# Second layer normalisation moved from VectorE to ScalarE, with its offset made on GpSimd

## The chip, the cores and the metric

The kernel runs on one core of a Trainium2 chip, and the metric is device time in microseconds (us). Five engines matter: TensorE (PE in the profile, its weight loads PEld), VectorE (DVE), ScalarE (ACT), GpSimd (POOL) and the queue that issues transfers (SP). Each works through its own instructions in order, and engines wait for one another by semaphores: an engine that waits holds up all that stands behind the wait in its own queue.

## The reference, cut to what matters

A decoder layer on x of 128 x 64 tokens with 128 features: self-attention with 16 heads, cross-attention on a context, and a routed feed-forward part with 8 experts. Each part reads a normalised x and adds its result to x.

```
def _layernorm(x, axis=-1, eps=1e-05):
    m = jnp.mean(x, axis=axis, keepdims=True)
    v = jnp.var(x, axis=axis, keepdims=True)
    return (x - m) / jnp.sqrt(v + eps)
...
x = x + _L0_attn_ref(_layernorm(x, axis=-1), ...)
x = x + _L0_xattn_ref(ctx_1024, _layernorm(x, axis=-1), ...)
x = x + _L0_ffn_ref(_layernorm(x, axis=-1), ...)
```

The change touches the normalisation ahead of the two attentions: (x - m) times the inverse deviation, for each token. The third normalisation, in the router, is left as it is.

## The kernel before

Tokens lie on the 128 partitions, so x is 64 tiles of 128 x 128 in `x_all`. Four tiles make a block: 16 blocks of self-attention (b = 0 to 15), then the same 16 of cross-attention (b = 16 to 31), in one pipelined program, `attention`. A block is worked off in two steps, h = 0 and h = 1, of two tiles each (t = 0 and t = 1); n counts the steps. After the attentions come `router` and `experts`, which the change leaves alone.

For each tile of a step: PE makes the scores of all heads (`scores`, L442), DVE adds the bias (`add_bias`, L713) and takes the largest score of each row (`maximum`, L718), POOL subtracts it (`subtract_max`, L861), ACT takes the exponential (`exponential`, L596), PE transposes (`transpose_probs`, L455), ACT copies that out of PSUM (`evacuate_probs`, L601), PE multiplies with the values (L468). DVE divides by the sums (`normalise_out`, L722 and L724), PE transposes once more (L477), ACT copies (`evacuate_out`, L606), PE projects (`project_out`, L483), and DVE adds the result to x (`residual`, L731).

Beside it each block is made ready two blocks ahead. DVE takes mean and variance of block b+3 (`statistics`, L662 and L669, into `mv`) in step h = 1; POOL makes the inverse deviation (`inverse_deviation`, L817 and L820, into `rstd`) in the same step, ahead of the step's first `subtract_max`. DVE normalises block b+2 into `xn` (`normalise`, L676, four instructions of one tile) in step h = 0, between the first `add_bias` and the `residual`; its order in that step is add_bias, normalise, residual, maximum, add_bias, maximum, normalise_out. PE transposes `xn` in step h = 1 (L386), ACT copies it to `xT` (L562). The projections of block b+1 run in the present block: q in h = 0 (L402, copied by ACT at L582 or L580), k in h = 0 (copied at L575 in the self half, L573 in the cross half), v in h = 1 (L426, L591). POOL spreads k (`spread_k`, L826, four instructions) in h = 1, ahead of `inverse_deviation`, and adds the output bias to x (`add_out_bias`, L845) at the end of h = 1. In the cross half POOL also makes the mask (L835, L839) in h = 0.

ACT's order in step h = 0 is: exponential of the step before (t = 1), q copy, two copies of L601, k copy, exponential (t = 0), two copies of L601, the copy L606. Every order is written out by hand in the functions named `body`, and no scheduler changes it.

Of the kernel before, what the change touches and what calls it, by code (L numbers as in the profile page):

```python
# [6 lines left out]
ACT = mybir.ActivationFunctionType  # L7
# [8 lines left out]
P = 128  # L16
# [5 lines left out]
BLOCK = 4  # L22
# [106 lines left out]
def attention(nc, a, x_all, cst, w1, w2, s_we, empty, mean3, rstd3):  # L129
    ctx = ExitStack()  # L130
    with ctx:
# [41 lines left out]
        nil = sb("nil", [P, BLOCK])  # L173
        rstd = [sb(f"rstd{i}", [P, BLOCK]) for i in range(2)]
        stats3 = sb("stats3", [P, BLOCK, 6])
        mv3 = sb("mv3", [P, BLOCK, 2])
# [49 lines left out]
        s_rstd = sem("s_rstd")  # L226
        s_ln = sem("s_ln")
        s_xT = sem("s_xT")
        s_xTe = sem("s_xTe")
# [320 lines left out]
        def _(act):  # L550
# [3 lines left out]
            def cross_bias_terms():  # L554
# [3 lines left out]
                act.activation(sc[:, 0:1], scal[:, 2:3], ACT.Exp).then_inc(s_xba, 1)  # L558

            def evacuate_x(b):  # L560
                act.wait_ge(s_xT, b + 1)
                act.activation(xT[:, :, :], front_ps[:, :, :], ACT.Copy).then_inc(s_xTe, 1)  # L562
# [41 lines left out]
            def evacuate_out(n):  # L604
                act.wait_ge(s_oT, n + 1)
                act.activation(oT[:, :, :], oT_ps, ACT.Copy).then_inc(s_oTe, 1)  # L606

            evacuate_x(0)
            evacuate_k(0, 0)
            act.wait_ge(s_qb, 1)  # L610
            evacuate_q(0, 0, 0, probT_ps[:, 0:BLOCK, :])
            act.wait_ge(s_vz, 6)
            evacuate_v(0, 0, probT_ps[:, BLOCK:2 * BLOCK, :])
            evacuate_x(1)
            cross_bias_terms()

            def body(block0, att, first):
                for n, u, b in steps(block0):
# [11 lines left out]
                    if h == 0 and near is not None:  # L630
                        evacuate_k(b + 1, near)
                    if h == 1 and far is not None:
                        evacuate_x(b + 2)
# [14 lines left out]
        def _(dve):  # L648
# [10 lines left out]

            def statistics(b, par, att):  # L660
                for t in range(BLOCK):
                    dve.bn_stats(stats[:, t, :], x_tile(b * BLOCK + t, att)).then_inc(s_bn, 1)  # L662
                dve.wait_ge(s_bn, BLOCK * (b + 1))
                if not isinstance(b, int) or b >= 2:
                    dve.wait_ge(s_rstd, b - 1)
                    dve.wait_ge(s_ln, b - 1)
                    passed(dve, s_passed_v)
                for t in range(BLOCK):
                    ins = dve.bn_aggr(mv[par][:, t, :], stats[:, t, :])  # L669
                ins.then_inc(s_stat, 1)  # L670

            def normalise(b, par, att):
                dve.wait_ge(s_rstd, b + 1)
                after(dve, s_xT, b)
                for t in range(BLOCK):
                    ins = dve.scalar_tensor_tensor(out=xn[:, t, :], in0=x_tile(b * BLOCK + t, att),  # L676
                                                   scalar=mv[par][:, t, 0:1],
                                                   in1=rstd[par][:, t:t + 1].to_broadcast([P, D]),
                                                   op0=ALU.subtract, op1=ALU.mult)
                ins.then_inc(s_ln, 1)  # L680

# [70 lines left out]
            statistics(0, 0, 0)  # L752
            normalise(0, 0, 0)
            dve.wait_ge(s_x[1], 16)
            statistics(1, 1, 0)
            normalise(1, 1, 0)
            dve.wait_ge(s_bcol, 16)
# [12 lines left out]
            def body(block0, att, first):  # L770
                for n, u, b in steps(block0):
# [8 lines left out]
                    add_bias(n, h, 0, b, par, att)  # L780
                    if h == 0 and far is not None:
                        normalise(b + 2, par, far)
                    if not (first and u < 2):
# [18 lines left out]
        def _(pool):  # L802
# [10 lines left out]
            def inverse_deviation(b, par):  # L813
# [5 lines left out]
                after(pool, s_ln, b - 1)  # L819
                pool.tensor_tensor(rstd[par][:, :], vareps[:, :], mhalf[:, :], ALU.pow).then_inc(s_rstd, 1)  # L820

            def spread_k(b, par):
# [796 lines left out]
```

## Time and profile before

| | us |
|---|---|
| median of 3 runs | 904.45 (904.03 to 907.36) |
| the profiled execution | 904.66 |
| its span in the trace | 902.7 |
| DVE busy | 673.6 (75%) |
| PE busy | 624.6 (69%) |
| POOL busy | 581.3 (64%) |
| ACT busy | 504.5 (56%) |

The shares are of the whole span. The attentions take about the first 592 us of it, the router and the experts the rest. How to read the rows below: a row of the timeline has its start, its duration, engine, line, what it writes and reads, how many instructions are merged into it (x4), and in brackets how long the engine sat idle before it and whose end released it.

### The profile page before, as it was taken

What the parts mean: (1) busy time and instruction counts of PE and PEld (TensorE: products, weight loads), DVE (VectorE), ACT (ScalarE), POOL (GpSimd) and SP (SyncE); (2) the same over time, 40 slices, a digit from 0 to 9 for tenths busy, and PEclk for the clock granted to TensorE, in tenths of its full rate; (3) what the DMA queues carried; (4) which work ended last, traced back from release to release, by engine and by line L of the source; (5) the groups of instructions that cost most, each with busy time, mean ns of one, the idle gap of its engine ahead of it and who ended that gap; (6) DMA issues with size and microseconds to landing.
All of it is one profiled execution on the core that took longest, in us unless ns stands there. A gap on an engine that the chain in (4) does not pass through costs nothing. (4 is left out here: it accounts for less than half of the span.)

```text
span 902.7 us, 34400 instructions
## 1 busy us (share of the span) xinstructions
PE 624.6 (69%) x13129; PEld 463.0 (51%) x13129; DVE 673.6 (75%) x1760; ACT 504.5 (56%) x1017; POOL 581.3 (64%) x578
## 2 busy tenths in 40 slices
PE   7769898988988888888878888778102000079991
PEld 3557666666666666566656666533001000068881
DVE  6768989989997889888888887676996422256761
ACT  4547777777776666666766677536000234255650
POOL 5838788787886778878888788600000577637775
PEclk9989999999999999999999999879555555579996
DMA  8960000000001000000000030000000222245550
GB/s 237 319 164 6 0 0 0 0 0 0 0 2 27 16 18 16 14 25 15 13 13 24 14 95 2 3 1 0 0 0 0 75 102 104 94 122 159 162 146 23
DMA packets 50487, 45.41 MB, mean 50 GB/s; under 512 B 13209, under 2 KB 45411, under 8 KB 50428
## 3 DMA queue, kind: packets, MB, share of 16 engines
q1 hardware_dynamic: 45052, 31.94, 13.1%
q0 software_dynamic: 5376, 12.66, 4.0%
q8 instruction: 39, 0.64, 0.3%
q14 instruction: 20, 0.16, 0.1%
HBM read 22.41 MB, written 22.68 MB: 50 GB/s over the span
## 5 line engine op out<-in xcount | busy, mean ns | idle before, releaser
L861 POOL TENSOR_TENSOR logit<-logit,top 128x1024 f32<-128x1024 f32 x128 | 243.0, 1902 | 115.5 <-DVE top L718 115.3
L601 ACT ACTIVATE probT<-probT_ps 128x512 f32<-128x512 f32 x256 | 139.3, 595 | 80.0 <-PE probT_ps L455 79.2
L455 PE MATMUL probT_ps<-cst,logit 128*128 128x128 f32 x1024 | 141.0, 282 | 41.3 <-ACT logit L596 40.2
L596 ACT ACTIVATE logit<-logit 128x1024 f32<-128x1024 f32 x128 | 135.9, 1062 | 47.6 <-POOL logit L861 46.3
L718 DVE TENSOR_REDUCE top<-logit 128x16 f32<-128x1024 f32 x128 | 155.7, 1217 | 2.2
L455 PEld LDWEIGHTS probT_ps<-cst,logit 128*128 128x128 f32 x1024 | 112.4, 142 | 77.3 <-issue 62.3
L1061 POOL DMA_INDIRECT slots<-record,slot_of x64 | 61.7, 964 | 128.6 <-DVE record L1347 109.3
L468 PEld LDWEIGHTS out_ps<-v_bd,probT 128*32 128x32 f32 x8192 | 83.6, 111 | 59.2 <-issue 43.2
L468 PE MATMUL out_ps<-v_bd,probT 128*32 128x18 f32 x8192 | 96.8, 187 | 17.2 <-issue 8.3
L1441 POOL DMA_INDIRECT out<-res,token x72 | 71.3, 990 | 38.0 <-DVE res L1544 20.0
L1457 PE MATMUL f_xT_ps<-cst,f_record 128*128 128x128 f32 x72 | 21.7, 302 | 102.9 <-DMA f_record<-slots 102.5
L826 POOL TENSOR_SCALAR k_bd<-k_sb,cst 128x512 f32<-128x512 f32 x128 | 86.6, 695 | 2.3 <-issue 0.9
L1110 ACT ACTIVATE record<-x_all 128x128 f32 (+1 forms) x64 | 19.7, 307 | 115.8 <-DMA slots<-record,slot_of 115.8
L442 PE MATMUL score_ps<-k_bd,q_sb 32*64 32x256 f32 x2048 | 75.5, 390 | 12.2 <-issue 8.0
L713 DVE TENSOR_TENSOR logit<-score_ps,cst 128x1024 f32<-128x1024 f32 x64 | 77.5, 1212 | 5.6 <-PE score_ps L442 5.0
L713 DVE TENSOR_TENSOR logit<-score_ps,mbias 128x1024 f32<-128x1024 f32 x64 | 77.4, 1210 | 1.6 <-issue 1.4
L676 DVE SCALAR_TENSOR_TENSOR xn<-x_all,mv,rstd 128x128 f32<-128x128 f32 x128 | 71.0, 613 | 3.2 <-POOL rstd L820 3.2
L731 DVE TENSOR_TENSOR x_all<-x_all,out_ps 128x256 f32 (+1 forms) x64 | 26.9, 421 | 57.1 <-PE out_ps L483 56.2
L1457 PEld LDWEIGHTS f_xT_ps<-cst,f_record 128*128 128x128 f32 x72 | 10.5, 145 | 108.3 <-DMA f_record<-slots 107.2
L442 PEld LDWEIGHTS score_ps<-k_bd,q_sb 32*64 32x64 f32 x2048 | 44.7, 132 | 20.5 <-issue 15.9
L402 PE MATMUL front_ps<-xT,w_in 128*128 128x512 f32 x94 | 51.6, 630 | 2.4 <-ACT q_sb L582 1.6
L591 ACT ACTIVATE v_bd<-front_ps 64x256 f32<-64x256 f32 x124 | 49.3, 398 | 1.4 <-PE front_ps L426 0.3
(197 smaller groups left out, 1191.3 us busy)
## 6 DMA issues: line engine op xcount, KB each, us to landing
slots<-empty SPq DMA_DIRECT2D x1, 9288.0 KB, 38.0
f_record<-slots SPq DMA_DIRECT2D x72, 129.0 KB
ctx_in<-in_ctx SPq DMA_DIRECT2D x16, 256.0 KB, 2.8
w<-in_L_ffn_W SPq DMA_DIRECT2D x16, 128.0 KB, 2.5
out<-res,token POOLq DMA_INDIRECT x72
slots<-record,slot_of POOLq DMA_INDIRECT x64, 2.6
cst<-in_cst SPq DMA_DIRECT2D x1, 924.0 KB, 7.5
x_all<-in_x SPq DMA_DIRECT2D x2, 256.0 KB, 3.7
```

The costliest lines, as they stand in the source:

```text
L442: mm = pe.matmul(score_ps[64 * s:64 * s + 64, g, t, :, :], q_sb[par][CG * g:CG * g + CG, 2 * h + t, 64 * s:64 * s + 64], k_bd[par][CG * g: ...
L455: mm = pe.transpose(probT_ps[:, m, :], logit[2 * w + t][:, 2 * m:2 * m + 2, :], ident)
L468: mm = pe.matmul(o_ps[CG * g:CG * g + CG, t, m, :], probT[t][:, m, CG * g:CG * g + CG], v_bd[par][:, 2 * (2 * h + t) + g // 2, m], start=T ...
L596: act.activation(logit[2 * w + t][:, :, :], logit[2 * w + t][:, :, :], ACT.Exp).then_inc(s_prob, 1)
L601: act.activation(probT[t][:, 4 * half:4 * half + 4, :], probT_ps[:, 4 * half:4 * half + 4, :], ACT.Copy).then_inc(s_pTe, 1)
L676: ins = dve.scalar_tensor_tensor(out=xn[:, t, :], in0=x_tile(b * BLOCK + t, att), scalar=mv[par][:, t, 0:1], in1=rstd[par][:, t:t + 1].to_ ...
L713: dve.tensor_tensor(logit[2 * w + t][:, :, :].rearrange("p (g h) k -> p g h k", g=4), score_ps[:, :, t, :, :], bias.unsqueeze(1).unsqueeze ...
L718: dve.tensor_reduce(top[2 * w + t][:, :], logit[2 * w + t][:, :, :], AX.X, ALU.max).then_inc(s_top, 1)
L826: ins = pool.tensor_scalar(k_bd[par][:, :, h, :], k_sb[:, :].rearrange("p (t k) -> p t k", k=SEQ), cst[:, C_HEAD + h:C_HEAD + h + 1], 1.0, ...
L861: pool.tensor_tensor(logit[2 * w + t][:, :, :], logit[2 * w + t][:, :, :], top[2 * w + t][:, :].unsqueeze(2).to_broadcast([P, HEADS, SEQ]) ...
L1061: pool.indirect_dma_start(a["slots"], bass.IndirectOffsetOnAxis(ap=slot_of[u][:, :].bitcast(U32), axis=0), record[u][:, :], None).then_inc ...
L1441: pool.indirect_dma_start(a["out"], bass.IndirectOffsetOnAxis(ap=token[u][:, :].bitcast(U32), axis=0), res[u][:, :], None, bounds_check=TO ...
```

## The change

`normalise` goes from DVE's program to ACT's. It computes rstd * x + shift with ACT's per-partition scale and offset, so POOL makes shift = 0 - mean * rstd in two more instructions on 128 x 4 elements behind the inverse deviation, each behind a wait on the one before. On ACT the four instructions stand behind the k copy and ahead of the exponential of step h = 0; at the start those of block 0 come first, and those of block 1 behind the v copy of block 0. DVE keeps the statistics.

```
+            def normalise(b, par, att):
+                act.wait_ge(s_shift, b + 1)
+                after(act, s_xT, b)
+                for t in range(BLOCK):
+                    at = tiles(b * BLOCK + t, 1, att)
+                    ins = act.activation(xn[:, t, :], x_all[:, at, :].rearrange("p o d -> p (o d)"), ACT.Identity,
+                                         bias=shift[par][:, t:t + 1], scale=rstd[par][:, t:t + 1])
+                ins.then_inc(s_ln, 1)
...
+            normalise(0, 0, 0)
             evacuate_x(0)
...
             evacuate_v(0, 0, probT_ps[:, BLOCK:2 * BLOCK, :])
+            normalise(1, 1, 0)
             evacuate_x(1)
...
                         evacuate_k(b + 1, near)
+                    if h == 0 and far is not None:
+                        normalise(b + 2, par, far)
                     if h == 1 and far is not None:
                         evacuate_x(b + 2)
                     exponential(n, h, 0)
...
             def statistics(b, par, att):
+                after(dve, s_stat, b)
...
-                    dve.wait_ge(s_rstd, b - 1)
+                    dve.wait_ge(s_shift, b - 1)
                     dve.wait_ge(s_ln, b - 1)
...
-            def normalise(b, par, att):
-                dve.wait_ge(s_rstd, b + 1)
-                after(dve, s_xT, b)
-                for t in range(BLOCK):
-                    ins = dve.scalar_tensor_tensor(out=xn[:, t, :], in0=x_tile(b * BLOCK + t, att),
-                                                   scalar=mv[par][:, t, 0:1],
-                                                   in1=rstd[par][:, t:t + 1].to_broadcast([P, D]),
-                                                   op0=ALU.subtract, op1=ALU.mult)
-                ins.then_inc(s_ln, 1)
...
                     add_bias(n, h, 0, b, par, att)
-                    if h == 0 and far is not None:
-                        normalise(b + 2, par, far)
...
                 pool.tensor_tensor(rstd[par][:, :], vareps[:, :], mhalf[:, :], ALU.pow).then_inc(s_rstd, 1)
+                pool.wait_ge(s_rstd, b + 1)
+                pool.tensor_tensor(scaled[:, :], mv[par][:, :, 0], rstd[par][:, :], ALU.mult).then_inc(s_scaled, 1)
+                pool.wait_ge(s_scaled, b + 1)
+                pool.tensor_tensor(shift[par][:, :], nil[:, :], scaled[:, :], ALU.subtract).then_inc(s_shift, 1)
```

On ACT, in step h = 0 of block 1 (written out ahead of the loop), there stood before:

```order
L582 ACTIVATE q_sb0<-front_ps,q_bias 128x512
L601 ACTIVATE probT1<-probT_ps 128x512 x2
L575 ACTIVATE k_sb<-front_ps,b_col 128x512
L596 ACTIVATE logit0<-logit0 128x1024
L601 ACTIVATE probT0<-probT_ps 128x512 x2
L606 ACTIVATE oT<-out_ps 128x256
```

And in the changed kernel, whose line numbers are higher by 13 there (L609 is the exponential, L614 and L619 the copies, L588 the k copy):

```order
L595 ACTIVATE q_sb0<-front_ps,q_bias 128x512
L614 ACTIVATE probT1<-probT_ps 128x512 x2
L588 ACTIVATE k_sb<-front_ps,b_col 128x512
L569 ACTIVATE xn<-x_all,shift1,rstd1 128x128 x4
L609 ACTIVATE logit0<-logit0 128x1024
L614 ACTIVATE probT0<-probT_ps 128x512 x2
L619 ACTIVATE oT<-out_ps 128x256
```

Four instructions have come between the k copy and the exponential of the first tile; the rest of the order stands.

On POOL, in step h = 1 of the same block, before (`top` holds the row maxima, `vareps` the variance plus epsilon):

```order
L861 TENSOR_TENSOR logit1<-logit1,top1 128x1024
L826 TENSOR_SCALAR k_bd0<-k_sb,cst 128x8x64 x4
L817 TENSOR_SCALAR vareps<-mv0 128x4
L820 TENSOR_TENSOR rstd0<-vareps,mhalf 128x4
L861 TENSOR_TENSOR logit2<-logit2,top2 128x1024
L861 TENSOR_TENSOR logit3<-logit3,top3 128x1024
```

And in the changed kernel:

```order
L869 TENSOR_TENSOR logit1<-logit1,top1 128x1024
L834 TENSOR_SCALAR k_bd0<-k_sb,cst 128x8x64 x4
L821 TENSOR_SCALAR vareps<-mv0 128x4
L824 TENSOR_TENSOR rstd0<-vareps,mhalf 128x4
L826 TENSOR_TENSOR scaled<-mv0,rstd0 128x4
L828 TENSOR_TENSOR shift0<-nil,scaled 128x4
L869 TENSOR_TENSOR logit2<-logit2,top2 128x1024
L869 TENSOR_TENSOR logit3<-logit3,top3 128x1024
```

The two instructions for the offset stand between the inverse deviation and the subtraction of the maxima of step h = 1.

## Rows read from the trace of the kernel before

**Rows 1.** Windows: us, then busy us of each engine, granted clock, DMA.

```profile
30.00:60.00 30.00, 20.06 (x396) 15.49 (x392) 18.65 (x39) 14.44 (x25) 15.93 (x14) 0.83 0.94 261
60.00:330.00 270.00, 238.10 (x6117) 176.91 (x6116) 238.10 (x430) 196.49 (x344) 207.29 (x182) 1.00 0.03 8
350.00:620.00 270.00, 225.74 (x5152) 159.19 (x5152) 225.33 (x491) 174.42 (x310) 191.33 (x201) 0.97 0.07 18
```

**Rows 2.** Timeline of DVE in one block of the self half.

```profile
173.47 2.14 DVE L676 SCALAR_TENSOR_TENSOR xn<-x_all,mv,rstd 128x128 f32<-128x128 f32 x4
175.96 0.42 DVE L731 TENSOR_TENSOR x_all<-x_all,out_ps 128x256 f32 x1 [0.35 <-PE out_ps L483]
...
184.09 1.21 DVE L718 TENSOR_REDUCE top<-logit 128x16 f32<-128x1024 f32 x1
```

**Rows 3.** Timeline of POOL in the same block of the self half.

```profile
169.80 3.77 POOL L861 TENSOR_TENSOR logit<-logit,top 128x1024 f32<-128x1024 f32 x2
...
179.98 1.90 POOL L861 TENSOR_TENSOR logit<-logit,top 128x1024 f32<-128x1024 f32 x1 [0.48 <-DVE top L718]
181.97 2.69 POOL L826 TENSOR_SCALAR k_bd<-k_sb,cst 128x512 f32<-128x512 f32 x4
...
185.03 1.02 POOL L820 TENSOR_TENSOR rstd<-vareps,mhalf 128x4 f32<-128x4 f32 x1
186.02 3.76 POOL L861 TENSOR_TENSOR logit<-logit,top 128x1024 f32<-128x1024 f32 x2
```

**Rows 4.** Timeline of ACT, then of PE, in the same block.

```profile
178.90 0.69 ACT L575 ACTIVATE k_sb<-front_ps,b_col 128x512 f32<-128x512 f32 x1 [1.08 <-PE front_ps L402]
179.53 1.06 ACT L596 ACTIVATE logit<-logit 128x1024 f32<-128x1024 f32 x1
...
180.71 1.09 PE L455 MATMUL probT_ps<-cst,logit 128*128 128x128 f32 x8
```

**Rows 5.** Timeline of POOL in one block of the cross half.

```profile
313.01 1.90 POOL L861 TENSOR_TENSOR logit<-logit,top 128x1024 f32<-128x1024 f32 x1 [4.29 <-DVE top L718]
...
318.07 2.70 POOL L826 TENSOR_SCALAR k_bd<-k_sb,cst 128x512 f32<-128x512 f32 x4
...
322.12 3.94 POOL L861 TENSOR_TENSOR logit<-logit,top 128x1024 f32<-128x1024 f32 x2
```

**Rows 6.** Timeline of DVE, ACT and PE in that block.

```profile
311.38 0.42 DVE L731 TENSOR_TENSOR x_all<-x_all,out_ps 128x256 f32<-128x256 f32 x1 [1.98 <-PE out_ps L483]
...
314.23 0.60 ACT L573 ACTIVATE k_sb<-front_ps 128x512 f32<-128x512 f32 x1 [1.39 <-PE front_ps L402]
...
316.87 1.09 PE L455 MATMUL probT_ps<-cst,logit 128*128 128x128 f32 x8
...
320.47 1.21 DVE L718 TENSOR_REDUCE top<-logit 128x16 f32<-128x1024 f32 x1
```

**Rows 7.** Timeline of ACT in the router: two copies of one tile.

```profile
630.32 0.29 ACT L1110 ACTIVATE record<-x_all 128x128 f32<-128x128 f32 x1
630.52 0.29 ACT L1110 ACTIVATE record<-r_xn 128x128 f32<-128x128 f32 x1
```

**Rows 8.** Timeline of POOL, a later block of the cross half.

```profile
342.53 0.20 POOL L852 TENSOR_TENSOR mean<-mv,nil 128x4 f32 x1
342.82 0.19 POOL L854 TENSOR_SCALAR vareps<-mv 128x4 f32<-128x4 f32 x1
343.19 1.01 POOL L856 TENSOR_TENSOR rstd<-vareps,mhalf 128x4 f32 x1 [0.17 <-POOL vareps L854]
```

**Rows 9.** All instructions of L676: ns min/median/max, first and last start.

```profile
L676 DVE SCALAR_TENSOR_TENSOR xn<-x_all,mv,rstd x128: 336/344/1475, 7.1 to 533.3; 128x128 f32<-128x128 f32 x128
```

**Rows 10.** Timeline of the start: ACT's second xT copy, then two waits of PE.

```profile
14.42 0.60 ACT L562 ACTIVATE xT<-front_ps 128x512 f32<-128x512 f32 x1
...
41.97 0.67 PE L442 MATMUL score_ps<-k_bd,q_sb 32*64 32x256 f32 x10 [3.12 <-issue]
...
54.76 0.84 PE L468 MATMUL out_ps<-v_bd,probT 128*32 128x18 f32 x46 [5.15 <-issue]
```

More of the change, by code:

```diff
@@ L174, in attention @@
         rstd = [sb(f"rstd{i}", [P, BLOCK]) for i in range(2)]
+        scaled = sb("scaled", [P, BLOCK])
+        shift = [sb(f"shift{i}", [P, BLOCK]) for i in range(2)]
         stats3 = sb("stats3", [P, BLOCK, 6])
@@ L227, in attention @@
         s_ln = sem("s_ln")
+        s_scaled = sem("s_scaled")
+        s_shift = sem("s_shift")
         s_xT = sem("s_xT")
@@ L752, in _ @@
             statistics(0, 0, 0)
-            normalise(0, 0, 0)
             dve.wait_ge(s_x[1], 16)
             statistics(1, 1, 0)
-            normalise(1, 1, 0)
             dve.wait_ge(s_bcol, 16)
```

## The prediction, made before the changed kernel ran

> **What bounds the kernel now.** I read first the windows, to see which engine could be the limit. From 60 to 330 us, the self half, PE and DVE are each busy 238.1 of 270 us, POOL 207 and ACT 196 [rows 1]. So no engine is full, and the shares alone can't say whether taking work from DVE shortens anything. The order of events in one block does, so I read the timelines of single blocks next, from one first `subtract_max` of step h = 1 to the next.
>
> In the self half a block takes 186.02 - 169.80 = 16.22 us [rows 3]. Look at what ended last ahead of the second of these: POOL starts a subtraction at 179.98, and from there it does not stop: subtraction, spreading of k from 181.97 to 184.66, variance, inverse deviation from 185.03, and at 186.02 the subtraction [rows 3]. The row maximum which that subtraction needs was done by DVE at 184.09 + 1.21 = 185.30 [rows 2], 0.72 earlier. POOL's queue is the later of two routes here. The second route is nearly as long: the exponential of step h = 0 starts at 179.53, ends at 180.59, PE transposes from 180.71 [rows 4], and over ACT's copies, PE's output projection and DVE's `residual` it leads to the maximum at 184.09. With 0.08 from the end of a maximum to POOL, its slack against POOL's route is 186.02 - 185.38 = 0.64 us.
>
> Where is DVE's normalisation in this? Four instructions, 2.14 us from 173.47; then DVE sits idle 0.35 us ahead of `residual`, released by PE [rows 2]. In the cross half it is idle 1.98 us there [rows 6]. So the normalisation already ends before what stands behind it can start.
>
> In the cross half a block takes some 18.5 us, and POOL runs without a stop from 313.01 to the subtraction at 322.12 [rows 5]; the maximum for it is done at 320.47 + 1.21 = 321.68 [rows 6].
>
> **The change, part by part.** *Off DVE:* 2.14 us in each block leave DVE, and I count them as 0, because `residual` is released by PE and not by DVE. What was covered by PE's wait merely becomes a longer wait: 0.35 + 2.14 = 2.5 us. No instruction of PE, ACT or POOL that is late on either route waits for it, since `xn` is used only a step later. The added wait of `statistics` is on its own aggregate of the block before, long done: 0.
>
> *Onto POOL:* two instructions on 128 x 4 elements between the inverse deviation and the subtraction, each behind a wait on the one before. Such an instruction (L852) has 0.20 us and the next starts 0.29 after it; with a wait on a predecessor, 0.37 passed from L854 to L856 [rows 8]. Bounds: 2 x 0.29 = 0.58; or, with a wait of 0.18 behind the inverse deviation and another behind the product, 1.02 + 0.18 + 0.38 + 0.29 - 0.99 = 0.88. I take **0.7**, between the two as I saw waits of both lengths. Queued behind it are the subtraction of step h = 1, and so ACT's exponential and PE's transposes.
>
> *Onto ACT:* four instructions of 128 columns with two per-partition operands. A copy of 128 columns takes 0.29 and the next starts 0.20 later, so they overlap by 0.09 [rows 7]. A per-partition operand shows in the k copies: 0.69 with an offset column [rows 4], 0.60 without [rows 6], so 0.09 more. No row has two such operands. Bounds: no more than the plain copy, 0.20 each and 0.8 for four; or 0.29 + 2 x 0.10 without any overlap, 0.49 each and 1.96. I take 0.20 + 2 x 0.09 = 0.39 each, as the second operand is of the same kind as the first: **1.56 us** for four.
>
> The Trainium skill (ScalarE: Activation LUTs, What ACT_TABLE_LOAD costs) gives 186 ns plus 0.833 ns a column, about 93 ns for each pointer operand and 93 ns of overlap. As an estimate by that page it would be 4 x 0.386 = 1.54 us, and the sum would stay as it is to within 0.3 us. The same page's Rules for kernel authors say that adds and multiplies belong on VectorE rather than ScalarE.
>
> These 1.56 us stand between the k copy and the exponential of step h = 0, and everything of ACT behind them is queued. *Self half:* k copy at 178.90, next possible start 0.60 later, the four until 181.06; exponential until 182.12, PE 0.12 later at 182.24 in place of 180.71: 1.53 later. The maximum moves to 185.62, ends at 186.83, POOL could start at 186.91: **0.89** later than 186.02. POOL's own route gives 186.02 + 0.7 = 186.72. The later one counts, not the sum: 0.89 a block. *Cross half:* k copy at 314.23, next start 0.51 later, the four until 316.30, exponential until 317.36, PE at 317.48 in place of 316.87 [rows 6]: 0.61 later. The maximum ends at 322.29, POOL could start at 322.37; POOL's route gives 322.12 + 0.7 = 322.82. There POOL counts: **0.7** a block.
>
> *How many blocks.* Block 15 already makes a mask on POOL, so it belongs to POOL's kind. Self kind: blocks 3 to 14, 12 x 0.89 = 10.7. POOL kind: blocks 15 to 28 (block 28 is the last with an inverse deviation), 14 x 0.7 = 9.8. Block 2, behind a wait of PE, and block 29, with the ACT part alone: 0.7 + 0.5 = 1.2.
>
> *The start.* Block 1 is now normalised by ACT behind the v copy, after which the xT copy came at once at 14.42 [rows 10]. Four instructions and PE's transposes come in between: 1.56 + about 0.9 (estimated as one 0.6 copy's worth of PE work and two hand-overs) = 2.5 later, and block 0's own pieces may bring it to 4.5. But up to 55 us PE has waits of 3.12 and 5.15 us that no other engine ends [rows 10], while the DMA share is 0.94 [rows 1]; if these end at a fixed time, they swallow all of it. Bounds 0 and 4.5, taken **2**.
>
> Sum: 10.7 + 9.8 + 1.2 + 2 = 23.7. The profiled execution took 904.66 us (span 902.7, and 1.96 around it), which is 0.2 above the median, so both serve: 904.66 + 23.7 = **928.4 us**. Router and experts are unchanged and simply start later.
>
> **The rivals.** *ACT's work hides, POOL's doesn't.* If an instruction costs near its lower bound (four in 0.8 to 1.2 us), the ACT route in the self half stays below POOL's: 26 blocks x 0.7 = 18.2, with 0.7 for block 2 and 2 at the start 20.9: 925.6 us. It lies in my range.
>
> *DVE is the bound after all: faster.* For it: DVE is as busy as PE, 238.1 of 270 [rows 1], and the place is the queue ahead of `residual`. If the idle 0.35 there is an artefact and `residual` was in truth held by the normalisation, then 2.14 - 0.7 (POOL's new link) = 1.4 a block come free over 26 blocks: 36 us, about 868. It decides if DVE frees `residual` later than PE does in the old kernel. Against it: two halves show idle time released by PE, 0.35 and 1.98, and the second is not near. L676 takes 336 ns at least and 1475 at most [rows 9], so something else slows it, and that leaves with it. The Trainium skill (GPSIMD Engine Reference, Specifications) says that GpSimd shares its SBUF interfaces with VectorE, with contention for VectorE instructions with two SBUF inputs, which L676 is; by that rule POOL too could gain from its going.
>
> *Nothing measurable.* Both additions fall into idle time that I misjudged, ACT's 1.08 ahead of the k copy [rows 4] and POOL's 0.48 [rows 3]. But both idle times lie ahead of the additions, in order, and can't take them in. 905 us.
>
> *Both additions in full, or a lower clock.* If the routes add up (a block passes both once), it is 0.89 + 0.7 in the self half and 1.3 in the cross half: 12 x 1.6 + 14 x 1.3 + 3.2 = 41, 945 us. PE now waits 1.5 us ahead of its transposes in each self block; if the granted clock then falls from 1.00 to the 0.83 of the window 30 to 60 [rows 1], the 238 us of PE work there become 287, and it ends near 975.
>
> **How the numbers follow.** Forecast 0.63, ACT hidden 0.14, slower than both 0.10 (routes adding 0.06, clock 0.04), nothing measurable 0.05, faster 0.08. A measurement of this kernel can tell about 0.5% from no change. The lower bounds together (0.58 for 26 blocks, start 0, 0.6 for the rest) give 15.7, or 920; the upper ones (1.29 for the self blocks with 1.96 on ACT, 0.88 for the others, start 4.5, 1.5) give 33.8, or 938. Widened to the case in which the routes add up, the range is **916 to 945**; 0.13 lies below it and 0.04 above. Slower by over 0.5%: 0.87; within: 0.05; faster: 0.08.
>
> **What would show it.** Right: POOL's subtraction of step h = 1 some 0.7 behind the end of the inverse deviation; self blocks of 17.1 us and cross blocks of 19.2; four ACT instructions 0.39 apart that end where the exponential starts; DVE idle 2 to 2.5 us longer ahead of `residual`; in the self half that subtraction released by DVE's maximum, in the cross half following POOL's own work. Wrong: a self block of 16.9 (ACT hidden); idle time on DVE that does not grow, with shorter blocks (DVE the bound); a granted clock under 1.00 between 60 and 330 us; a first self block not later at 70 us would put the start at 0.

## The result: 2.6% slower, in the later of two routes in each half

The changed kernel takes **929.56 us** (median of 5 runs, 925.2 to 930.23) against 904.45 us before; the ratio is **1.0256**, 95% interval 1.0231 to 1.0282. The prediction was 928.4 us, with a range of 916 to 945. The profiled execution took 925.2 us, the lowest of the five: its mean granted TensorE clock is 0.888, that of the four others 0.877 to 0.881. Its span is 923.3 us against 902.7, so the traces have 20.6 us to explain; the 4 us between it and the other runs go with the clock, and the trace can't place them.

First the page's line of busy time and the windows of the changed kernel (us, then busy us of PE, PEld, DVE, ACT and POOL, granted clock, DMA share, GB/s), which answer to [rows 1]:

```profile
PE 624.3 (68%) x13129; PEld 461.2 (50%) x13129; DVE 606.9 (66%) x1632; ACT 551.4 (60%) x1145; POOL 592.4 (64%) x642
```

```profile
30.00:60.00 30.00, 22.99 (x564) 17.72 (x563) 17.51 (x29) 19.44 (x36) 20.78 (x23) 0.89 0.95 268
60.00:330.00 270.00, 227.53 (x5872) 168.23 (x5869) 198.40 (x346) 209.07 (x387) 201.87 (x201) 1.00 0.03 7
350.00:620.00 270.00, 214.90 (x5348) 157.84 (x5333) 192.31 (x418) 187.79 (x345) 207.61 (x237) 0.99 0.08 20
```

DVE lost 66.7 us of work (673.6 to 606.9), ACT gained 46.9, POOL 11.1, and in the self half no engine is busy more than 228 of 270 us: everybody waits more. The clock is 1.00 there, as before.

**Where the 20.6 us are.** POOL's variance instruction comes once a block at the same place in both programs, so the differences between its starts measure the blocks. Timeline of POOL, that instruction alone, at the borders of the two halves, before and then after:

```profile
70.73 0.20 POOL L817 TENSOR_SCALAR vareps<-mv 128x4 f32<-128x4 f32 x1
...
265.45 0.19 POOL L817 TENSOR_SCALAR vareps<-mv 128x4 f32<-128x4 f32 x1
...
525.14 0.19 POOL L817 TENSOR_SCALAR vareps<-mv 128x4 f32<-128x4 f32 x1
```

```profile
73.78 0.19 POOL L821 TENSOR_SCALAR vareps<-mv 128x4 f32<-128x4 f32 x1
...
279.03 0.19 POOL L821 TENSOR_SCALAR vareps<-mv 128x4 f32<-128x4 f32 x1
...
546.43 0.19 POOL L821 TENSOR_SCALAR vareps<-mv 128x4 f32<-128x4 f32 x1
```

| stretch | before | after | more | predicted |
|---|---|---|---|---|
| start and block 2 | 70.73 | 73.78 | 3.05 | 2 + 0.7 |
| 12 self blocks | 194.72 | 205.25 | 10.53, 0.88 each | 12 x 0.89 = 10.7 |
| 14 cross blocks | 259.69 | 267.40 | 7.71, 0.55 each | 14 x 0.7 = 9.8 |
| from there to the end of the span | 377.56 | 376.87 | -0.69 | 0.5 |
| span | 902.7 | 923.3 | 20.6 | 23.7 |

The last stretch was to grow by 0.5 us and shrank by 0.69: up to the router's first transposes by 0.34 (70.49 to 70.15), and in the router and the experts by 0.35. What shortened it stays open.

**One self block after.** Timeline of POOL, which answers to [rows 3]:

```profile
189.13 1.90 POOL L869 TENSOR_TENSOR logit<-logit,top 128x1024 f32<-128x1024 f32 x1 [0.48 <-DVE top L726]
191.13 2.69 POOL L834 TENSOR_SCALAR k_bd<-k_sb,cst 128x512 f32<-128x512 f32 x4
193.91 0.19 POOL L821 TENSOR_SCALAR vareps<-mv 128x4 f32<-128x4 f32 x1
194.18 1.02 POOL L824 TENSOR_TENSOR rstd<-vareps,mhalf 128x4 f32<-128x4 f32 x1
195.28 0.20 POOL L826 TENSOR_TENSOR scaled<-mv,rstd 128x4 f32<-128x4 f32 x1
195.56 0.20 POOL L828 TENSOR_TENSOR shift<-nil,scaled 128x4 f32<-128x4 f32 x1
```

One block earlier the same six end with this subtraction:

```profile
178.96 1.90 POOL L869 TENSOR_TENSOR logit<-logit,top 128x1024 f32<-128x1024 f32 x1 [0.38 <-DVE top L726]
```

Before, POOL went from the inverse deviation into the subtraction without a stop; now it sits idle 0.38 us behind the offset, released by DVE's maximum. The route over ACT has become the later one. Timeline of ACT, then PE, then DVE in that block, which answer to [rows 4] and [rows 2]:

```profile
188.05 0.69 ACT L588 ACTIVATE k_sb<-front_ps,b_col 128x512 f32<-128x512 f32 x1 [1.08 <-PE front_ps L406]
188.64 1.63 ACT L569 ACTIVATE xn<-x_all,shift,rstd 128x128 f32 x4
190.18 1.04 ACT L609 ACTIVATE logit<-logit 128x1024 f32<-128x1024 f32 x1
...
191.35 1.09 PE L459 MATMUL probT_ps<-cst,logit 128*128 128x128 f32 x8 [1.48 <-ACT logit L609]
...
185.12 0.42 DVE L739 TENSOR_TENSOR x_all<-x_all,out_ps 128x256 f32 x1 [1.89 <-PE out_ps L487]
...
194.38 0.42 DVE L739 TENSOR_TENSOR x_all<-x_all,out_ps 128x256 f32 x1 [2.16 <-PE out_ps L487]
194.72 1.21 DVE L726 TENSOR_REDUCE top<-logit 128x16 f32<-128x1024 f32 x1
```

From the k copy to the exponential it is 190.18 - 188.05 = 2.13 us, where it was 0.63 [rows 4]: 1.50 more. PE waits 1.48 us ahead of its transposes for it, and DVE 2.16 us ahead of the residual of h = 1. In h = 0, where the normalisation stood, DVE's idle time ahead of the residual grew from 0.35 to 1.89.

**One cross block after.** Timeline of POOL, then DVE, which answer to [rows 5] and [rows 6]:

```profile
328.25 1.90 POOL L869 TENSOR_TENSOR logit<-logit,top 128x1024 f32<-128x1024 f32 x1 [4.22 <-DVE top L726]
...
336.36 1.02 POOL L824 TENSOR_TENSOR rstd<-vareps,mhalf 128x4 f32<-128x4 f32 x1
337.45 0.20 POOL L826 TENSOR_TENSOR scaled<-mv,rstd 128x4 f32<-128x4 f32 x1
337.73 0.20 POOL L828 TENSOR_TENSOR shift<-nil,scaled 128x4 f32<-128x4 f32 x1
337.88 3.90 POOL L869 TENSOR_TENSOR logit<-logit,top 128x1024 f32<-128x1024 f32 x2
...
326.62 0.42 DVE L739 TENSOR_TENSOR x_all<-x_all,out_ps 128x256 f32<-128x256 f32 x1 [3.95 <-PE out_ps L487]
...
336.20 1.21 DVE L726 TENSOR_REDUCE top<-logit 128x16 f32<-128x1024 f32 x1
```

Here POOL still goes on without a stop, and the maximum is done at 336.20 + 1.21 = 337.41, ahead of 337.88. From inverse deviation to subtraction it is 1.52 us where it was 186.02 - 185.03 = 0.99 [rows 3]: POOL's new link is 0.53 us long. DVE's idle time ahead of the residual of h = 0 grew here from 1.98 [rows 6] to 3.95.

**All instructions.** Groups of the lines view (count, busy us and mean ns, idle time ahead and its releaser), two of the changed kernel, then the residual before:

```profile
L569 ACT ACTIVATE xn<-x_all,shift,rstd 128x128 f32 (+1 forms) x128 | 52.4, 481 | 0.5 <-POOL shift L828 0.4
...
L739 DVE TENSOR_TENSOR x_all<-x_all,out_ps 128x256 f32 (+1 forms) x64 | 27.0, 421 | 138.6 <-PE out_ps L487 138.6
...
L731 DVE TENSOR_TENSOR x_all<-x_all,out_ps 128x256 f32 (+1 forms) x64 | 26.9, 421 | 57.1 <-PE out_ps L483 56.2
```

DVE's residual waits 138.6 us in all, for PE; before it waited 57.1. DVE gave up 66.7 us of work and got 81.5 us of waiting.

**The start.** Timeline of ACT, then PE, which answer to [rows 10]; the last row is PE's in the first experiment below, in which ACT still has nothing to normalise:

```profile
15.49 1.65 ACT L569 ACTIVATE xn<-x_all,shift,rstd 128x128 f32<-128x128 f32 x4
18.34 0.60 ACT L575 ACTIVATE xT<-front_ps 128x512 f32<-128x512 f32 x1 [1.21 <-PE front_ps L390]
...
47.49 1.14 PE L446 MATMUL score_ps<-k_bd,q_sb 32*64 32x256 f32 x10 [3.11 <-issue]
...
57.83 0.59 PE L472 MATMUL out_ps<-v_bd,probT 128*32 128x18 f32 x46 [1.76 <-issue]
...
57.81 0.84 PE L472 MATMUL out_ps<-v_bd,probT 128*32 128x18 f32 x46 [5.00 <-issue]
```

The second xT copy is 3.9 us later (14.42 before). Of PE's two waits that no engine ends the first is as long as before, the second has shrunk from 5.15 to 1.76: it took in part of the delay, and block 2 ends 3.05 us later. How much of this ACT's instructions cost isn't shown. In the first experiment below ACT's second xT copy comes at 14.58, nearly as before, and PE's wait still ends at 57.81 and block 2 still ends 3.05 us later; in the second, which only leaves work out, block 2 ends 1.08 us later.

### The profile page after: what moved, and what is told of

The parts are those of the page before. It is cut to its first block and busy times, and to the rows that moved or that the text cites. A ratio compares the mean times of both kernels' runs of the same rounds, so it can differ in the third digit from the quotient of the medians.

```text
span 923.3 us, 34523 instructions
## 1 busy us (share of the span) xinstructions
PE 624.3 (68%) x13129; PEld 461.2 (50%) x13129; DVE 606.9 (66%) x1632; ACT 551.4 (60%) x1145; POOL 592.4 (64%) x642
## 5 line engine op out<-in xcount | busy, mean ns | idle before, releaser
L614 ACT ACTIVATE probT<-probT_ps 128x512 f32<-128x512 f32 x256 | 139.1, 595 | 69.3 <-PE probT_ps L459 68.6
L609 ACT ACTIVATE logit<-logit 128x1024 f32<-128x1024 f32 x128 | 135.7, 1060 | 29.5 <-POOL logit L869 29.4
L739 DVE TENSOR_TENSOR x_all<-x_all,out_ps 128x256 f32 (+1 forms) x64 | 27.0, 421 | 138.6 <-PE out_ps L487 138.6
L472 PE MATMUL out_ps<-v_bd,probT 128*32 128x18 f32 x8192 | 95.9, 187 | 15.6 <-ACT probT L614 7.5
L569 ACT ACTIVATE xn<-x_all,shift,rstd 128x128 f32 (+1 forms) x128 | 52.4, 481 | 0.5 <-POOL shift L828 0.4
```

The source lines that it names most:

```text
L472: mm = pe.matmul(o_ps[CG * g:CG * g + CG, t, m, :], probT[t][:, m, CG * g:CG * g + CG], v_bd[par][:, 2 * (2 * h + t) + g // 2, m], start=T ...
L569: ins = act.activation(xn[:, t, :], x_all[:, at, :].rearrange("p o d -> p (o d)"), ACT.Identity, bias=shift[par][:, t:t + 1], scale=rstd[p ...
L609: act.activation(logit[2 * w + t][:, :, :], logit[2 * w + t][:, :, :], ACT.Exp).then_inc(s_prob, 1)
L614: act.activation(probT[t][:, 4 * half:4 * half + 4, :], probT_ps[:, 4 * half:4 * half + 4, :], ACT.Copy).then_inc(s_pTe, 1)
```

## Experiments

Each was timed beside the kernel before on the same chip (median 907.5 to 909.0 us there). My theory: DVE's normalisation was never on the path; ACT's four instructions lengthen one route, POOL's two another, and the later one counts. The rivals: DVE is the bound, or the routes add up. Block lengths below come, as in the table above, from POOL's variance instruction, and they are the test: the medians also hold the stretch up to the end of block 2 (70.73 us before, 71.81 to 80.45 in these runs) and the last stretch (377.56 before, 374.41 to 379.65), whose changes no theory here forecasts.

### Each part alone

POOL's offset alone, with DVE's normalisation left where it was:

```
                 pool.tensor_tensor(rstd[par][:, :], vareps[:, :], mhalf[:, :], ALU.pow).then_inc(s_rstd, 1)
+                pool.wait_ge(s_rstd, b + 1)
+                pool.tensor_tensor(scaled[:, :], mv[par][:, :, 0], rstd[par][:, :], ALU.mult).then_inc(s_scaled, 1)
+                pool.wait_ge(s_scaled, b + 1)
+                pool.tensor_tensor(shift[par][:, :], nil[:, :], scaled[:, :], ALU.subtract).then_inc(s_shift, 1)
```

> The kernel before with POOL's two instructions for the offset added and nothing else: VectorE still normalises, the offset is read by nobody. Theory (the later of two routes counts, POOL's own route is the later one before the change): each block with an inverse deviation is 0.53 us longer, which is what the changed kernel's POOL rows show from the inverse deviation to the subtraction (1.52 us in place of 0.99). 27 blocks, 14 us: 918.5 us; self blocks 16.7, cross blocks 19.1. Rival, VectorE is the bound: POOL's work hides, 904.5. Rival, routes add up: also 14 us here, but then the ACT part alone must cost no more than 0.92 - 0.53 = 0.39 a self block.

Measured: **933.33 us**, ratio 1.0297 (1.0272 to 1.0321), in ratio above the whole change, though the two intervals overlap. The link is what it should be: most self blocks of 16.71 to 16.75 and most cross blocks of 19.08 us, each 0.53 more than before. But five of the last seven measured cross blocks took 20.25 to 21.67. Timeline of PE in one of them, then the window around it (columns as above):

```profile
453.87 1.56 PE L459 MATMUL probT_ps<-cst,logit 128*128 128x128 f32 x8 [1.98 <-ACT logit L600]
...
457.93 2.08 PE L406 MATMUL front_ps<-xT,w_in 128*128 128x512 f32 x2
```

```profile
440.00:460.00 20.00, 16.78 (x378) 11.77 (x377) 16.25 (x33) 11.95 (x21) 15.54 (x18) 0.86 0.06 15
```

PE waited 1.98 us for the exponential; behind that its transposes took 1.56 us in place of 1.09 and its projection 2.08 in place of 1.13: part of this time at 1.2 GHz and not 2.4 (granted clock 0.86). The five blocks lost 104.7 - 5 x 19.08 = 9.3 us to it. That loss was not in my sum, nor were 3.05 us at the start and 2.09 in the last stretch.

DVE without the normalisation from block 2 on (the tiles of block 1 are used again, so x comes out different), and nothing put in its place:

```
                 after(dve, s_xT, b)
+                if not (isinstance(b, int) and b < 2):
+                    passed(dve, s_ln)
+                    return
```

> The kernel before without VectorE's normalisation from block 2 on (it is left out: the tiles of block 1 stay in the buffer and are used again), nothing added elsewhere. Theory: those 2.1 us a block are hidden by a wait for PE, so 904.5 us within 2, blocks of 16.2 and 18.5 us, and VectorE idle some 2.1 us longer ahead of the residual. Rival, VectorE is the bound: up to 1.8 us a block over 30 blocks, some 850 to 880 us.

Measured: **905.29 us**, ratio 0.996 (0.9943 to 0.9976); twelve self blocks take 194.77 us against 194.72, fourteen cross blocks 259.58 against 259.69. Timeline of DVE in one step h = 0:

```profile
177.08 0.42 DVE L734 TENSOR_TENSOR x_all<-x_all,out_ps 128x256 f32 x1 [2.49 <-PE out_ps L483]
```

The 0.35 us of idle time in [rows 2] has become 2.49 = 0.35 + 2.14, as the prediction had it. The median is 0.2 to 0.6% below the kernel before, for which the trace shows no shorter block; the rival in which DVE is the bound wanted 36 us, and falls.

ACT's four instructions alone, written to a spare buffer, DVE's and POOL's work as before:

```
+            def repeat(b, par, att):
+                act.wait_ge(s_rstd, b + 1)
...
+                    ins = act.activation(spare[:, t, :], x_all[:, at, :].rearrange("p o d -> p (o d)"), ACT.Identity,
+                                         bias=mv[par][:, t, 0:1], scale=rstd[par][:, t:t + 1])
...
+                    if h == 0 and far is not None:
+                        repeat(b + 2, par, far)
```

> The kernel before with ACT's four instructions added at the place where the change puts them, writing to a buffer that nobody reads (scale from the inverse deviation, offset column from the mean), and no offset on POOL; VectorE still normalises. Theory: the route over ACT's exponential is 1.56 us longer and had 0.64 of slack in the self half, so self blocks are 17.1 us (+0.92); in the cross half 0.61 later at PE against 0.36 of slack gives 18.8 (+0.25). 12 x 0.92 + 14 x 0.25 + 0 to 4 at the start: 919 to 923 us. Rival, the routes add up: 0.39 a self block and 0 a cross block, 909 to 913.

Measured: **927.63 us**, ratio 1.0213 (1.0194 to 1.0232). Most self blocks take 17.0 to 17.2, most cross blocks 18.8 us (18.45 to 18.6 before), as expected. The median is above the 919 to 923 expected; block 2 ends 6.00 us later than before.

The changed kernel with the offset on DVE, between the first bias addition and the residual, where [rows 2] show DVE to have time:

```
+            def offset(b, par):
+                dve.wait_ge(s_rstd, b + 1)
+                dve.scalar_tensor_tensor(out=shift[par][:, :], in0=mv[par][:, :, 0], scalar=-1.0,
+                                         in1=rstd[par][:, :], op0=ALU.mult, op1=ALU.mult).then_inc(s_shift, 1)
```

> The changed kernel with the offset made by one VectorE instruction behind the first add_bias of step h = 0 in place of the two on POOL. Theory: self blocks stay at 17.1 us, as the ACT route is the later one there; cross blocks fall from 19.1 to 18.8, where the ACT route then ends. 929.5 - 14 x 0.3 = 925 us. Rival, the routes add up: 0.53 less in each of 27 blocks, 915.

Measured: **928.71 us**, ratio 1.0235 (1.0213 to 1.0258). Most self blocks 17.0 to 17.2, cross blocks mostly 18.8; the cross half takes 263.93 us, 3.5 less than in the changed kernel, as expected. Beside the changed kernel's 17.1 and 19.1 these four runs say: in the self half ACT's part alone gives the whole loss and POOL's link nothing on top of it; in the cross half ACT's part costs 0.3 and POOL's 0.53, and the changed kernel pays 0.55, not 0.8. The later route counts.

### Out of the way

ACT's normalisation in step h = 1, of block b+3, behind the xT copy, so that it isn't ahead of the exponential that made the route late:

```
                     if h == 1 and far is not None:
                         evacuate_x(b + 2)
+                    if h == 1 and att_of(b + 3, att) is not None:
+                        normalise(b + 3, 1 - par, att_of(b + 3, att))
                     exponential(n, h, 0)
```

> The changed kernel with ACT's four instructions moved from step h = 0 to step h = 1, behind the xT copy (they then make the tile of block b + 3), offset on POOL as before. Theory: ACT waits 1.1 us for POOL's subtraction there in the kernel before, and 0.53 longer with the offset on POOL, so the four hide, and POOL's route is the later one everywhere: self blocks 16.7, cross blocks 19.1, 919 to 923 us with the start. The clock: with the offset alone PE waited 1.98 us ahead of the transposes of step h = 1 in cross blocks, and in five of them the clock fell and they took 20.3 to 21.7 us; here the same wait is to be expected, so up to 10 us more, 933. Rival, ACT's instructions cost 0.92 wherever they stand: self blocks 17.1 or more.

Measured: **935.45 us**, ratio 1.0308 (1.0284 to 1.0332). It is 2 us above the upper end of what was expected. Self blocks of 16.7 us: ACT's work is hidden and POOL's link is left. Cross blocks of 19.09, and from the seventh on six of eight at 20.2 to 21.7 us, with a granted clock of 0.91 from 400 to 540 us. It is the first experiment again: the link is cheap, the clock is not.

The kernel before, with POOL's inverse deviation between the two subtractions of h = 1 and not ahead of both:

```
-                    if h == 1 and next_stats is not None:
-                        inverse_deviation(b + 3, 1 - par)
                     subtract_max(n, h, 0)
+                    if h == 1 and next_stats is not None:
+                        inverse_deviation(b + 3, 1 - par)
```

> The kernel before with POOL's inverse deviation moved by one place, behind the first subtraction of step h = 1 instead of ahead of it; VectorE normalises, nothing added. Theory: POOL's own route is the later one before, by 0.64 in the self half and 0.36 in the cross half, and becomes 1.27 shorter, so the ACT route counts: self blocks 15.6, cross blocks 18.2 where nothing else comes in. 904.5 - 12 x 0.64 - 14 x 0.36 = 892 us. In the cross half two deviations then stand between the subtractions and delay the second exponential by 1.27, which may give those 5 us back or more. Rival, PE or VectorE is the bound with 88% busy: 904.5.

Measured: **907.52 us**, ratio 0.9997 (0.998 to 1.0013). The theory missed: self blocks became longer, 16.45 us in place of the 15.6 expected, cross blocks 18.44 in place of 18.2. POOL is off the path, so what took its place? Timeline of DVE:

```profile
161.02 2.87 DVE L676 SCALAR_TENSOR_TENSOR xn<-x_all,mv,rstd 128x128 f32<-128x128 f32 x4
163.82 0.41 DVE L731 TENSOR_TENSOR x_all<-x_all,out_ps 128x256 f32 x1
```

The normalisation takes 2.87 us here, not 2.14, and no idle time is left ahead of the residual. Beside it POOL runs the second subtraction (160.04 to 161.94) and the addition of the output bias (161.90 to 163.22). So here DVE should be the bound; the next run leaves its normalisation out from block 2 on, on top of the same move (both edits shown above).

> The kernel with POOL's inverse deviation between the two subtractions of step h = 1, and VectorE's normalisation left out from block 2 on (as in the earlier run without it: the tiles of block 1 are used again). Theory: with POOL's route cut short VectorE's normalisation has become the later one ahead of the residual (it took 2.9 us there beside two instructions of POOL with two inputs, and the residual followed with no idle time), so without it self blocks fall from 16.45 to 15.7 us or less. Where POOL's route was uncut its removal changed nothing. 12 x 0.75 and cross blocks 18.3: some 893 to 897 us. Rival: something else holds the self blocks at 16.45, and nothing changes.

Measured: **892.32 us**, ratio 0.983 (0.9805 to 0.9856); self blocks 15.66 to 15.77, cross blocks 18.0. The same removal that was worth nothing in the kernel before is worth 0.75 us a self block once POOL's link is off the path.

Can DVE's normalisation stand where it hurts less? First in step h = 1, beside POOL's spreading of k:

```
                     add_bias(n, h, 0, b, par, att)
-                    if h == 0 and far is not None:
+                    if h == 1 and far is not None:
                         normalise(b + 2, par, far)
```

> A version meant to beat the kernel before: the inverse deviation between the two subtractions of step h = 1, and VectorE's normalisation kept on VectorE but moved from step h = 0 to step h = 1, between the first add_bias and the residual, where POOL spreads k with one-input instructions. Theory: it takes 1.14 us there (its time at the start, with POOL not in the way) against 0.7 us of VectorE's idle time, so the maximum of step h = 1 is 0.4 later: self blocks 15.9 to 16.1, cross blocks 18.3: 897 to 901 us, against 907 for the kernel before on this chip. Rival: POOL's spreading slows it as well, over 2 us: self blocks 17.

Measured: **922.88 us**, ratio 1.0173 (1.0132 to 1.0214); self blocks 16.8, most cross blocks 19.0 to 19.1, as its rival had it. Timeline of DVE, and of POOL:

```profile
170.42 2.05 DVE L676 SCALAR_TENSOR_TENSOR xn<-x_all,mv,rstd 128x128 f32<-128x128 f32 x4
172.39 0.41 DVE L731 TENSOR_TENSOR x_all<-x_all,out_ps 128x256 f32 x1
```

```profile
169.32 2.75 POOL L826 TENSOR_SCALAR k_bd<-k_sb,cst 128x512 f32<-128x512 f32 x4
```

Beside POOL's one-input instructions it takes 2.05 us and again leaves DVE no idle time.

Second, the other way round: DVE's work stays, and POOL's addition of the output bias moves, by a wait for the next normalisation, into POOL's idle time in h = 0:

```
             def add_out_bias(b, att, later=0):
-                pool.wait_ge(s_ln, b + 1)
+                pool.wait_ge(s_ln, b + 1 + later)
...
-                        add_out_bias(b + 1, near)
+                        add_out_bias(b + 1, near, 2 if next_stats is not None else 0)
```

> The kernel before, with VectorE keeping the normalisation. GpSimd's inverse deviation stands between the two subtractions of step h = 1, as in the run inverse_between, and its addition of the output bias (1.32 us, behind the last subtraction of h = 1) also waits for the next normalisation, so that it runs in GpSimd's idle 2.2 us and not beside the normalisation. Theory (in inverse_between the normalisation was the later route, because it took 2.87 us beside GpSimd's subtraction and addition of the bias): only some 0.9 us of the subtraction then lie beside it, it takes about 1.9 us, VectorE's residual is released by TensorE again, self blocks of 15.7 to 15.8 us and cross blocks of 18.0 to 18.1 as in the run without the normalisation: 12 x 0.75 + 14 x 0.4 = 14.6 us less than inverse_between, 892 to 895 us, faster than both kernels. Rival (the normalisation's length comes from the subtraction alone, 1.90 us with two inputs, and moving the bias changes nothing): it stays at 2.8 us, blocks stay at 16.4 and 18.4 us, 907 us. Second rival (the waiting addition now holds up GpSimd's subtraction of h = 0): self blocks of 16.5 us or more, 908 us or more.

Measured: **896.75 us**, ratio **0.9848** (0.982 to 0.9876), faster than both kernels. Timeline of DVE, then POOL:

```profile
157.50 1.86 DVE L676 SCALAR_TENSOR_TENSOR xn<-x_all,mv,rstd 128x128 f32<-128x128 f32 x4
159.37 0.42 DVE L731 TENSOR_TENSOR x_all<-x_all,out_ps 128x256 f32 x1
...
159.56 1.28 POOL L845 TENSOR_TENSOR x_all<-x_all,b_out 128x512 f32 x1 [1.14 <-DVE xn L676]
161.00 1.91 POOL L861 TENSOR_TENSOR logit<-logit,top 128x1024 f32<-128x1024 f32 x1 [0.15 <-DVE top L718]
```

The normalisation falls to 1.86 us, self blocks to 15.67 to 15.76 and most cross blocks to 18.0: the lengths of the run without any normalisation. The median is 2 us above the band that was expected; block 2 ends at 75.68 us, 4.95 later than in the kernel before.

A further move made it worse: on top of the inverse deviation between the subtractions, the final deviation of the cross half (L852 to L856) went behind the second subtraction too:

```
-                    if h == 1 and att == 1 and not (static and b < BLOCKS + 2):
-                        final_deviation(b - BLOCKS - 2)
                     subtract_max(n, h, 1)
                     if h == 1 and near is not None:
                         add_out_bias(b + 1, near)
+                    if h == 1 and att == 1 and not (static and b < BLOCKS + 2):
+                        final_deviation(b - BLOCKS - 2)
```

> As the run with the inverse deviation between the two subtractions of step h = 1, and in the cross half the deviation for the router (L852 to L856) moved from there to the end of the step, behind the output bias, where POOL waits 2.8 us. Theory: self blocks 15.6, cross blocks 18.2, 892 us; against the run without this second move it gains where two deviations between the subtractions delay the second exponential. Rival: VectorE's aggregate of the statistics for the router waits for POOL there and holds the next add_bias, cross blocks 18.6 or longer.

Measured: **926.31 us**, ratio 1.0186 (1.0159 to 1.0213): self blocks as without this edit, the first four cross blocks 17.5 to 18.1 us, and from the seventh on 20.2 to 20.7 us at a granted clock of 0.92, so that part of their length is the clock's. Timeline of DVE:

```profile
410.56 0.38 DVE L743 BATCH_NORM_AGGREGATE mv<-stats 128x2 f32<-128x6 f32 x4 [3.18 <-POOL vareps L854]
```

DVE's aggregate overwrites what the final deviation reads, and waits 3.18 us for it; the bias addition and the residual are queued behind.

### The changed kernel with POOL's link moved

```
-                    if h == 1 and next_stats is not None:
-                        inverse_deviation(b + 3, 1 - par)
                     subtract_max(n, h, 0)
+                    if h == 1 and next_stats is not None:
+                        inverse_deviation(b + 3, 1 - par)
```

> The changed kernel, with GpSimd's inverse deviation and both offset instructions moved from ahead of the first subtraction of step h = 1 to between the two subtractions. Theory (of two routes the later one counts; in the self half it is ScalarE's, in the cross half GpSimd's): self blocks stay at 17.1 us although GpSimd's link is gone there, cross blocks fall from 19.1 to the 18.8 us that ScalarE's part alone gave; 14 x 0.28 = 4 us less than the changed kernel, some 924 us. Rival (the two additions add up, or GpSimd's link is in both halves): self blocks of 16.6 and cross blocks of 18.5 us, 12 x 0.5 + 14 x 0.6 = 14 us less than the changed kernel, some 914 us.

Measured: **950.03 us**, ratio 1.0437 (1.0413 to 1.0461). Both theories missed. Most self blocks take 17.74 to 17.82, cross blocks 18.55 to 18.8 for the first four and mostly 20.1 behind them. Timeline of POOL, then ACT, in a self block:

```profile
149.57 1.90 POOL L869 TENSOR_TENSOR logit<-logit,top 128x1024 f32<-128x1024 f32 x1 [3.00 <-DVE top L726]
...
153.36 1.90 POOL L869 TENSOR_TENSOR logit<-logit,top 128x1024 f32<-128x1024 f32 x1
...
155.29 1.06 ACT L609 ACTIVATE logit<-logit 128x1024 f32<-128x1024 f32 x1 [0.56 <-POOL logit L869]
```

and of ACT in a later cross block, where the final deviation also stands between the two subtractions:

```profile
414.72 1.06 ACT L609 ACTIVATE logit<-logit 128x1024 f32<-128x1024 f32 x1 [1.89 <-POOL logit L869]
```

POOL's instructions between the two subtractions delay the second one, that delays ACT's exponential of t = 1, and this exponential stands at the head of ACT's queue for the next step h = 0: q copy, k copy, normalisation, exponential. There POOL's link and ACT's normalisation lie on one route and add. The sizes fit: against the run with the same order and no normalisation at all (self blocks of 15.66 to 15.77, later cross blocks of 18.0 us) these blocks are 2.1 us longer, and ACT's 1.54 and POOL's 0.53 make 2.07; only the first four cross blocks are longer by less, 0.5 to 1.3. Ahead of the first subtraction they lie on two routes, and the later one counts.

## Why the prediction came out right, and where it didn't

- **Work off DVE counts 0: right.** The run without the normalisation shows it, to 0.1 us over each half. One expected size was too large: DVE's idle time in h = 0 was to grow by 2 to 2.5 us, and grew by 1.54 in the self block and 1.97 in the cross block; by 2.14 it grew only where nothing else was changed.
- **ACT's four instructions: right.** 0.39 each was forecast; from the first's start to the exponential's it is 190.18 - 188.64 = 1.54 us against 1.56. The Trainium skill's figures (ScalarE: Activation LUTs, What ACT_TABLE_LOAD costs) give 186 + 107 + 2 x 93 = 479 ns for one as an estimate, and the trace agrees with 481 ns.
- **Self half, 0.89 a block: right** (0.88), and by the step named, POOL's subtraction released by DVE's maximum.
- **Cross half, POOL's link: the mechanism right, the term mis-sized.** 0.7 was taken between 0.58 and 0.88; it measured 0.53, below both bounds. The second instruction starts 0.28 behind the first, but the subtraction starts 0.15 behind the second, where I had counted 0.29 (between two small instructions, [rows 8]). Over 14 blocks this is 2.1 of the 3.1 us between the sum, 23.7, and the 20.6 measured.
- **Start, 2 us: near in size, its cause not shown.** 3.05 with block 2, where 2.7 was counted. PE's wait swallowed part of ACT's delay, as one of the two bounds had it, but the run with the offset alone lost the same 3.05 without that delay, so that the size is partly luck.
- **The last stretch, 0.5: missed.** Block 29 was to cost 0.5 us, and the whole stretch behind block 28 became 0.69 shorter: 1.2 of the 3.1 us. Why stays open.
- **Routes don't add up: right here, but as I put it too general.** The run with the link between the subtractions shows them adding, 0.63 us a self block (212.77 us for the twelve against 205.25), because there they lie on one route.
- **The clock rival did not happen in the changed kernel** (1.00 in the window), **but such a loss is real.** I priced it for the self half, behind PE waits of 1.5 us; there the waits are 1.48 and the clock stayed. It shows in the cross half of three runs (the offset alone, ACT's work in the second step, both deviations moved), in which PE's longest waits are 1.93 to 2.00 us; with the offset alone it cost 1.2 to 2.6 us in a block. In the cross half of the changed kernel PE's longest wait is 1.39 us, in the kernel before 1.45.
- **The forecast's closeness to the median is partly luck.** It is 3.2 us above the execution that was traced, 925.2, as the terms are (23.7 against 20.6); the other runs lie 4 us higher, at a lower mean clock. In which stretch they lose that stays open, since only one run is traced.

## What to carry to other kernels

Before moving work off an engine, look at who releases the instruction behind that work; if another engine does, the move gives nothing, however busy the engine is, and the receiving engine's queue pays. Then draw the routes that meet at the instruction which starts each block: of additions on two parallel routes only the route that ends later costs, additions on one route cost their sum, and a shift by one place in the program can turn the first case into the second. Where two engines slow each other, moving the neighbour's work can gain more than moving one's own.

## What the runs showed of the hardware that was not expected

**DVE beside POOL.** The same four normalising instructions take 1.13 us with POOL idle (the last row below), 1.86 to 2.14 where one two-input instruction of POOL lies beside part of them, 2.05 beside POOL's one-input spreading, and 2.87 to 3.04 where two two-input instructions of POOL follow each other there. The four are not slowed alike. In the run with the inverse deviation between, the first ends at 161.02 + 1.07 = 162.09, 0.15 us behind POOL's subtraction (161.94), the second at 162.01 + 1.35 = 163.36, 0.14 behind POOL's bias addition (163.22), and the other two take 0.34 us each, as with POOL idle. So there DVE's instruction lasted until the one of POOL beside it was over. POOL loses less: its bias addition takes 1.27 to 1.28 us alone, 1.32 in that run, and 1.41 (from 173.53) in the self block of [rows 2], where DVE's first instruction had started 0.06 ahead of it. The Trainium skill (GPSIMD Engine Reference, Specifications) names this contention for VectorE instructions with two SBUF inputs; the trace agrees, with the numbers above. Timeline of DVE in the run with the inverse deviation between, then in a cross block of the run with the bias addition moved:

```profile
161.02 1.07 DVE L676 SCALAR_TENSOR_TENSOR xn<-x_all,mv,rstd 128x128 f32<-128x128 f32 x1
...
162.01 1.35 DVE L676 SCALAR_TENSOR_TENSOR xn<-x_all,mv,rstd 128x128 f32<-128x128 f32 x1
```

```profile
323.06 1.13 DVE L676 SCALAR_TENSOR_TENSOR xn<-x_all,mv,rstd 128x128 f32<-128x128 f32 x4
```

**The clock inside a steady loop.** The granted clock fell in some blocks and not in others that run the same instructions with the same wait: with the offset alone, a block of 19.08 us follows one of 21.67, and PE waits 1.97 us in it too. Whether the wait of some 2 us is the cause was not tried apart. All three kernels that have it lost clock in several cross blocks; but the changed kernel with POOL's link moved lost it in one as well (387.90 to 409.16 us, granted clock 0.92), in which PE's longest wait is 1.34 us.
